# First-step weight preparation reordered, and operations moved inside the steps and the last part, of a fused RWKV-6 and FP4 FFN block

### Which function is being tuned?

```python
xn = layernorm(x)
# attention: 5 mixes, each x + (x_last - x) * (lambda + lora)
xm = xn + dxa * miu_x
miu = lambda_ + einsum('btfi,fic->fbtc', tanh(xm @ A_lora).reshape(b, t, 5, -1), B_lora)
w_in, k_in, v_in, r_in, g_in = xn[None] + dxa[None] * miu
k, v, r, g = k_in @ Wk.T, v_in @ Wv.T, r_in @ Wr.T, silu(g_in @ Wg.T)
w = td_miu + tanh(w_in @ td_A) @ td_B
# per head: y_t = r_t @ (S + u * k_t v_t);  S = exp(-exp(w_t)) * S + k_t v_t
attn = (groupnorm(y) * g) @ Wo.T
# FFN: fp4 scales each block of 16 by max|.|/6 and rounds to the FP4 grid
h = silu(fp4(xn) @ fp4(w_gate).T) * (fp4(xn) @ fp4(w_up).T)
out = x + attn + fp4(h) @ fp4(w_down).T
```

### Which lines change?

In the first step the four loads that the first matmuls need (identity, vectors, the two LoRA loads) are started from ACT under a semaphore of their own. SP loads the gate and up weights directly after the first input, in two transfers, ahead of the other constants. The weight operations of the first step are placed earlier in the lists of DVE, ACT, POOL and PE, and the wait for all constants moves from ahead of the first transposes to the first mix on PE.

In the later steps the layer-norm statistics of the next input are split: `head_sums` (four `bn_stats`) stays, and `head_stats` (the small combining operations) goes behind `head_norm`. On POOL `add_x_decay` and the K mix go ahead of `y_scale`, and `head_rstd` goes behind the V mix. The store of a step becomes two transfers: batch rows 0 to 2 without the wait for the last FFN row, and then row 3. In `finish` the copy `hidden(step, 2)` on ACT goes ahead of the third `hidden_abs` and of `affine`, and the last `ffn_round` on DVE goes ahead of `gated`.

```diff
-        s_const, s_raw = sem("s_const"), sem("s_raw")
+        s_early, s_const, s_gu0, s_gu1, s_raw = sem("s_early"), sem("s_const"), sem("s_gu0"), sem("s_gu1"), sem("s_raw")
         s_xl, s_store = [sem(f"s_xl{n}") for n in range(XBUFS)], sem("s_store")
...
         out_v = out.rearrange("b (c t) k -> c t b k", t=L)
-        CONST_LOADS = 18
+        EARLY_LOADS = 4
+        CONST_LOADS = 14
+        GU_EARLY = -(-2 * PIECE // C)
...
                 sp.wait_ge(s_att, through(step))
+                sp.dma_start(out_v[step, :, 0:B - 1], ot[:, 0:B - 1]).then_inc(s_store, 16)
                 sp.wait_ge(s_fo, through(step, 4))
-                sp.dma_start(out_v[step], ot).then_inc(s_store, 16)
+                sp.dma_start(out_v[step, :, B - 1:B], ot[:, B - 1:B]).then_inc(s_store, 16)
             load(0)
-
-            sp.dma_start(vec[:], vecs).then_inc(s_const, 16)
-            sp.dma_start(ident_sb, ident).then_inc(s_const, 16)
-            sp.dma_start(walora[:, :, 0:MIXES * R_LORA], w_lora.rearrange("(h p) c -> p h c", p=P)).then_inc(s_const, 16)
-            sp.dma_start(walora[:, :, P + R_LORA:P + HS],
-                         w_lora.rearrange("(h p) c -> p h c", p=P)[:, :, R_LORA * G_MIX:R_LORA * (G_MIX + 1)]).then_inc(s_const, 16)
+            gu_rows = w_gu.rearrange("(j p) c -> p j c", p=P)
+            gu_raw = raw[:, 0:4 * PIECE].rearrange("p (j c) -> p j c", c=C)
+            sp.dma_start(gu_raw[:, 0:GU_EARLY], gu_rows[:, 0:GU_EARLY]).then_inc(s_gu0, 16)
+            sp.dma_start(gu_raw[:, GU_EARLY:], gu_rows[:, GU_EARLY:]).then_inc(s_gu1, 16)
             for t, mixes in enumerate(LORA_AT):
...
             sp.dma_start(wproj[:].rearrange("p w h c -> p (w h) c"), w_proj.rearrange("(w p) c -> p w c", p=P)).then_inc(s_const, 16)
-            sp.dma_start(raw[:, 0:4 * PIECE].rearrange("p (j c) -> p j c", c=C), w_gu.rearrange("(j p) c -> p j c", p=P)).then_inc(s_raw, 16)
+            sp.dma_start(consts[:, 0:2 * HALVES], head_ones).then_inc(s_raw, 16)
             sp.dma_start(raw[:, 4 * PIECE:6 * PIECE].rearrange("p (j c) -> p j c", c=I), w_dn.rearrange("(j p) c -> p j c", p=P)).then_inc(s_raw, 16)
             sp.dma_start(masks_sb[:], masks).then_inc(s_raw, 16)
-            sp.dma_start(consts[:, 0:2 * HALVES], head_ones).then_inc(s_raw, 16)
             load(1)
...
                 store(step)
-            sp.wait_ge(s_store, 16 * CHUNKS)
+            sp.wait_ge(s_store, 32 * CHUNKS)
...
                     hidden_transposes(prev, 1)
+                else:
+                    weight_transposes(0)
                 pe.wait_ge(s_lh, through(step))
...
                     pe.wait_ge(s_xnt, through(step))
+                    pe.wait_ge(s_const, 16 * CONST_LOADS)
...
                     down(prev, 1)
+                else:
+                    weight_transposes(1)
...
                 if not tail:
-                    weight_transposes(0)
-                    weight_transposes(1)
+                    weight_transposes(2)
                 if tail:
...
                     gate_up(prev, 7)
-                else:
-                    weight_transposes(2)
                 if tail:
...
-            pe.wait_ge(s_const, 16 * CONST_LOADS)
+            pe.wait_ge(s_early, 16 * EARLY_LOADS)
             head_transposes(0)
...
                 if not tail:
-                    weight_abs(0)
                     weight_abs(1)
+                    weight_abs(2)
                 act.wait_ge(s_lora, through(step))
...
                     hidden(prev, 1)
+                else:
+                    weight_abs(3)
+                    weight_copy(0)
+                    weight_copy(1)
                 act.wait_ge(s_tda, through(step))
...
                 act.activation(tdh[:], pair[0][:, 0:N // 2], ACT.Tanh).then_inc(s_tdh, 1)
-                if not tail:
-                    weight_abs(2)
                 if tail:
...
                 if not tail:
+                    weight_copy(2)
+                    weight_abs(4)
                     head_abs(step)
-                    weight_abs(3)
-                    weight_copy(0)
-                    weight_copy(1)
                 if tail:
...
                 if not tail:
-                    weight_copy(2)
+                    weight_abs(5)
                 if tail:
...
                 act.copy(rr[:], pair[1][:].rearrange("p (n t) -> p n t", t=L)).then_inc(s_r, 1)
-                if not tail:
-                    weight_abs(4)
                 if tail:
...
                     hidden(prev, 3)
-                else:
-                    weight_abs(5)
...
                 silu(step, 7)
+                hidden(step, 2)
                 hidden_abs(step, 3)
                 affine(step)
-                hidden(step, 2)
                 hidden(step, 3)
...
+            act.dma_start(ident_sb, ident).then_inc(s_early, 16)
+            act.dma_start(vec[:], vecs).then_inc(s_early, 16)
+            act.dma_start(walora[:, :, 0:MIXES * R_LORA], w_lora.rearrange("(h p) c -> p h c", p=P)).then_inc(s_early, 16)
+            act.dma_start(walora[:, :, P + R_LORA:P + HS],
+                          w_lora.rearrange("(h p) c -> p h c", p=P)[:, :, R_LORA * G_MIX:R_LORA * (G_MIX + 1)]).then_inc(s_early, 16)
             act.wait_ge(s_pinit, 1)
             head_xn(0)
-            act.wait_ge(s_const, 16 * CONST_LOADS)
+            act.wait_ge(s_early, 16 * EARLY_LOADS)
+            weight_abs(0)
             head_xnt(0)
...
                 if n == 0:
-                    v.wait_ge(s_raw, 64)
+                    v.wait_ge(s_gu0, 16)
+                if n == 2:
+                    v.wait_ge(s_gu1, 16)
                 if n >= 2:
...
-            def head_stats(step):
+            def head_sums(step):
                 v.wait_ge(s_xl[step % XBUFS], through(step // XBUFS, 16))
...
                     v.bn_stats(lnst[:, b, :], xl[:, step % XBUFS, b, :]).then_inc(dve_own, dve_did.one())
+
+            def head_stats(step):
                 v.wait_ge(dve_own, dve_did.total())
...
                 if later(step):
-                    v.wait_ge(s_store, before(step, 16))
+                    v.wait_ge(s_store, before(step, 32))
                 v.tensor_tensor(ot, pair[1][:].rearrange("p (b c) -> p b c", b=B), xl[:, step % XBUFS], ALU.add).then_inc(s_att, 1)
...
                 weight_norm(0)
-                shift_mix(step)
                 weight_norm(1)
                 weight_round(0)
+                weight_round(1)
+                v.wait_ge(s_early, 16 * EARLY_LOADS)
+                shift_mix(step)
+                weight_norm(2)
+                weight_norm(3)
+                weight_round(2)
                 stream(step, W_MIX, 0, pair[0])
                 stream(step, K_MIX, 1, pair[1])
-                weight_round(1)
-                weight_norm(2)
+                weight_round(3)
+                weight_low(0)
+                v.wait_ge(s_raw, 48)
+                for h in range(HALVES):
+                    v.tensor_scalar(bonus_w[:, h, :], bonus_w[:, h, :], vec[:, U_BONUS + h:U_BONUS + h + 1], None, ALU.mult).then_inc(dve_own, dve_did.one())
+                weight_low(1)
                 stream(step, V_MIX, 2, pair[1])
-                weight_round(2)
+                weight_norm(4)
                 head_norm(step)
-                weight_norm(3)
+                weight_low(2)
+                weight_round(4)
+                stream(step, R_MIX, 3, pair[1])
                 head_round(step)
-                weight_round(3)
-                stream(step, R_MIX, 3, pair[1])
-                weight_low(0)
-                weight_low(1)
+                weight_norm(5)
                 stream(step, G_MIX, 4, pair[0])
-                weight_low(2)
                 decay_tree(step)
-                weight_norm(4)
+                weight_round(5)
                 products(step)
-                weight_round(4)
-                weight_norm(5)
-                weight_round(5)
...
                 if step + 1 < CHUNKS:
-                    head_stats(step + 1)
+                    head_sums(step + 1)
                 ffn_product(prev, 5)
...
                 head_norm(step)
+                if step + 1 < CHUNKS:
+                    head_stats(step + 1)
                 decay_tree(step)
...
                 ffn_scale(step, 3)
+                ffn_round(step, 3)
                 gated(step)
-                ffn_round(step, 3)
                 add_down(step, 2)
...
                 if not tail:
+                    head_sums(step + 1)
                     head_stats(step + 1)
...
             v.wait_ge(s_pinit, 1)
+            head_sums(0)
             head_stats(0)
-            v.wait_ge(s_const, 16 * CONST_LOADS)
-            v.wait_ge(s_raw, 64)
-            for h in range(HALVES):
-                v.tensor_scalar(bonus_w[:, h, :], bonus_w[:, h, :], vec[:, U_BONUS + h:U_BONUS + h + 1], None, ALU.mult).then_inc(dve_own, dve_did.one())
             first_front(0)
...
```

(14 more changed lines are left out.)

### What did one profiled run look like?

The page is one execution under the profiler, slowest core; times in us unless marked ns, Lnnn a source line. Parts: engine busy times, 40 slices in busy tenths (PEclk is TensorE's granted clock), DMA queues, the critical chain, the costliest instruction groups (busy, mean ns, idle before and its releaser), DMA issues.

```text
span 719.6 us, 16569 instructions
## 1 busy us (share of the span) xinstructions
PE 642.0 (89%) x7034; PEld 465.0 (65%) x7034; DVE 575.5 (80%) x919; ACT 314.7 (44%) x578; POOL 261.2 (36%) x160
## 2 busy tenths in 40 slices
PE   1358699899989999899989999899999999999977
PEld 0124587467946688377855688477865688576965
DVE  1479889887897789977898788987798878887782
ACT  1205365353826336262736426272645437352621
POOL 2154225531362414731262413731254312741150
PEclk9959899899998999899998999899998999999997
DMA  7300000000000100000000000001000000000000
GB/s 208 119 0 1 1 3 2 0 29 32 4 0 1 31 32 1 1 28 4 32 0 1 30 32 2 0 1 32 32 0 1 1 32 3 1 0 3 32 0 29
DMA packets 13545, 13.74 MB, mean 19 GB/s; under 512 B 1504, under 2 KB 13216, under 8 KB 13472
## 3 DMA queue, kind: packets, MB, share of 16 engines
q1 hardware_dynamic: 13472, 12.70, 5.5%
HBM read 8.50 MB, written 4.19 MB: 18 GB/s over the span
## 4 chain that ended last, share of the span: by engine, by line
PE 69%; DVE 16%; POOL 5%; issue 4%; SPq 2%; ACT 2%; DMA 1%; DVEq 0%; ACTq 0%; POOLq 0%
PE gu L348 14%; PE pair L339 12%; PE ft L381 10%; PE pair L417 7%; PE pair L328 4%; PE pair L447 4%; PE pair L559 4%; PE ft L374 3%; DVE gnst L1149 2%; PE pair L459 2%; PE pair L468 2%; DVE rk_all L1096 2%; DVE lns L979 2%; DVE lns L976 1%; POOL xx L1336 1%
## 5 line engine op out<-in xcount | busy, mean ns | idle before, releaser
L1347 POOL TENSOR_TENSOR raw<-hv,hsc 128x704 f32<-128x704 f32 x32 | 44.4, 1387 | 166.1 <-DVE hv L953 166.1
L381 PE MATMUL ft<-wdn,raw 128*128 128x256 f32 (+1 forms) x384 | 98.4, 399 | 4.5 <-ACT raw L767 3.9
L1341 POOL TENSOR_TENSOR xx<-xx,xnt 128x1024 f32<-128x1024 f32 x32 | 75.9, 2373 | 71.9 <-DVE xx L1030 71.9
L339 PE MATMUL pair<-xx,wproj 128*128 128x512 f32 x192 | 98.9, 670 | 0.6 <-POOL xx L1341 0.6
L348 PE MATMUL gu<-wgu_hi,xqt_hi 128*128 128x352 f32 x256 | 90.4, 353 | 1.7 <-DVE hv L1045 1.7
L381 PEld LDWEIGHTS ft<-wdn,raw 128*128 128x128 f32 (+1 forms) x384 | 70.1, 193 | 29.0 <-issue 10.9
L348 PE MATMUL gu<-wgu_hi,xqt_lo 128*128 128x352 f32 x256 | 83.3, 325 | 0.0
L348 PE MATMUL gu<-wgu_lo,xqt_hi 128*128 128x352 f32 x256 | 83.2, 325 | 0.0
L339 PEld LDWEIGHTS pair<-xx,wproj 128*128 128x128 f32 x192 | 40.7, 218 | 58.3 <-issue 58.3
L1096 DVE TENSOR_TENSOR rk_all<-rk_all,dt 128x1024 f32<-128x1024 f32 x48 | 58.9, 1227 | 23.5 <-PE pair L417 23.2
L740 ACT ACTIVATE sg<-gu 128x352 f32<-128x352 f32 x64 | 29.7, 464 | 89.8 <-PE gu L348 88.2
(11 more groups left out here) (152 smaller groups left out, 1272.5 us busy)
## 6 DMA issues: line engine op xcount, KB each, us to landing
xl<-in_x SPq DMA_DIRECT2D x8, 512.0 KB, 3.8
out<-raw SPq DMA_DIRECT2D x8, 512.0 KB, 2.8
raw<-in_w_gu SPq DMA_DIRECT2D x1, 1408.0 KB, 9.5
wproj<-in_w_proj SPq DMA_DIRECT2D x1, 1280.0 KB, 6.3
raw<-in_w_dn SPq DMA_DIRECT2D x1, 704.0 KB, 10.1
wblora<-in_b_lora SPq DMA_DIRECT2D x10, 32.0 KB, 1.9
walora<-in_w_lora SPq DMA_DIRECT2D x1, 160.0 KB, 3.1
wtdb<-in_td_b SPq DMA_DIRECT2D x2, 64.0 KB, 2.5
```

The costliest lines, as they stand in the source:

```text
L339: mm = pe.matmul(to[:, h * N:(h + 1) * N], wproj[:, w, k, h * P:(h + 1) * P], xx[:, f, k, :], start=(k == 0), stop=(k == HALVES - 1))
L381: mm = pe.matmul(dn, hxt[0:w, t, :], wdn[0:w, t, :], start=(t == 0), stop=(t == KT - 1))
L1341: pool.tensor_tensor(x3, x3, xnt0, ALU.add).then_inc(s_xx, 1)
L1347: pool.tensor_tensor(blocked(hx[:, b % 2, :]), row_blocks(b), bcast(hsc[:, b % 2, 0, :], BLOCK), ALU.mult).then_inc(s_hx, 1)
```

### How fast was the old version?

| | |
|---|---|
| time, median of 3 runs (lowest, highest) | 720.76 us (719.9, 721.91) |
| time of the profiled execution | 721.44 us |
| its span | 719.6 us |
| PE busy | 642.0 us, 89% |
| DVE busy | 575.5 us, 80% |
| ACT, POOL busy | 314.7 us, 261.2 us |
| mean granted TensorE clock | 0.947 of full speed |

### What happened to the run time?

Run time went down by 7.0%.

The changed kernel takes 670.52 us (median of 4 runs, 668.35 to 672.22) against 721.34 us (719.9 to 722.4, 4 runs) for the kernel before. The ratio is 0.9297, with a 95% interval from 0.9277 to 0.9316.

The account below looks back on a forecast made before the run. The prediction took PE to bound the later steps and a late-fed chain through DVE and POOL the first step. Its terms summed as 15 + 18 + 4 = 37 us, giving 684 us, range 673 to 699 us.

Parts of the forecast that it names:

- clock term: Later steps: a later matmul group runs at a lower clock after the wait; at full clock, up to 2 us more a step.
- Later steps: The steps after the first, bounded by PE: earlier decay mix and matmuls at full clock, counted as 18 us in all.
- the wait would vanish: Later steps: PE's 2.20 us wait for the decay mix goes; about 2.4 us in six steps, some 2 us in the seventh.
- First step: Gate and up weights loaded first, so the first mixing operation starts some 6 us sooner; the step gives about 15 us.
- 30 us was estimated: First step: the decay mix on POOL no longer queues behind weight scaling and starts at 30 us instead of 41.48 us.
- the first rescale at 65 to 70 us: First step: less weight work between the decays and the first rescale, expected at 65 to 70 us instead of 82.98 us.
- Last part: End of kernel: hidden copy ahead of the affine operations frees the third down product; with smaller last store about 4 us.
- The way to the other side: Later statistics release the next input too late, ScalarE delays the V copy 3 us a step: 730 us; slower 0.03.

### Why the prediction fell short: right causes, a clock term far too small

**The main cause.** The later steps gave 36 of the 49 us between the two profiled spans: six of them fell from 82.0 to 76.4 us, the seventh from 78.35 to 76.37 us. With the moves of the later steps alone the kernel took 685.19 us against 720.84 us. In each of the six, TensorE (PE) had stood idle for 2.20 us because the decay mix came late, and the projections behind it then ran at half clock. Two things were won together. Counted on PE, one step of 81.96 us became 76.43 us because PE worked 3.3 us less for the same matmuls (busy 78.79 before, 75.47 us after) and stood idle 2.2 us less (3.17 before, 0.96 us after). That the slow spell follows from the wait in these steps, and costs time by itself, an experiment shows: when five unused matmuls filled the wait of the old kernel in these steps, with the mixes as late as before, the clock stayed at 1.00 and each of the six steps took 79.65 us (706.44 us in all), 2.3 us less. Bringing the mixes earlier gives the other 3.2 us (79.65 to 76.43): while they come late, PE at full clock has to wait for them again, so part of the 3.3 us shows only with the earlier mixes.

**Later steps: forecast 18 us, measured 36 us. This is the step that failed.** That the wait would vanish was right, and so was the reason: two tiny VectorE operations and GpSimd's scaling of y stood ahead of the decay mix. Putting either of them back cost 1.5 to 1.6 us a step, and more in the one or two steps where the clock fell again (684.42 us in all with the scaling put back, 680.21 us with the statistics put back). The size of this term was right too: 2.4 us a step for the wait in six steps and 2 us in the seventh, where PE's idle time fell by 2.2 us and the seventh step by 2.0 us. The term that was mis-sized is the clock: the forecast called it "up to 2 us more" a step, but what is left of the 18 us for it is 1.6 us for all steps together, and PE's matmuls became 3.3 us a step shorter, 20 us in six. The rows of the old kernel would have given its size: the K projection took 5.05 us there, and 3.67 us in the seventh later step, where the clock did not fall; four stretches of 2 us at 0.66, 0.50, 0.50 and 0.64 of the clock had lost 3.4 us of work. Counted as likely, at 2 us in six steps, the term gives 12 us in place of 1.6, and the forecast moves from 684 to about 674 us. That the total was off by less than this part is luck: the first step gave 5 us less than forecast.

**First step: forecast 15 us, measured 9.7 us.** That VectorE (DVE) stood idle for 14.74 us behind the constant loads, and need not, was right: it now starts the weights at 7.22 us, and the decay mix follows at 33.45 us in place of 41.48 us (30 us was estimated). What failed here is the end, the first rescale at 65 to 70 us; it came at 74.79 us, where it had been at 82.98 us. The forecast had no term for VectorE operations that take longer in the new order. The same 108 operations of the first step took 76.68 us where they had taken 69.85 us, and from 43.3 to 70.2 us DVE had no gap: the second half of the rounding of the first input, now beside an operation of GpSimd, took 3.08 us where it had taken 1.23 us. The last projection then waited 3.10 us for the G mix and ran at a clock of 0.50, 6.68 us in place of the 3.67 us at full clock. That the clock would fall here too was not in the sum. How far it falls varies: in the two runs that undo one of the later steps' moves, whose first step is the same, this projection took 5.37 us, the first rescale came at 72.9 and 73.0 us, and the first step took 93.5 and 93.6 us, a gain of 11.6 us. These causes are read from the traces; the first step's part was not run by itself.

**Last part: forecast 4 us, measured 3.4 us.** The copy moved ahead of the affine operations and freed the third down product, as argued, but the near agreement is in part luck. Counted from the start of the last step's recurrence matmuls, the result of that product is added 4.8 us earlier. The product itself, at 0.54 of the clock before and at full after, takes 3.05 us in place of 5.53 us, which was not in the sum. The last store ends 1.2 us sooner behind the last addition. Some 2.5 us are lost in between, where PE newly waits 2.13 us for GpSimd and a projection takes 4.74 us in place of 3.62 us. The last part was not run by itself either; with the later steps' moves alone, the first step, the last part and the store together were left with 14.7 us.

**The way to the other side** was that the later statistics would release the next input too late and hold up ScalarE, to 730 us. No wait of PE came from it: after the change, PE's waits in the six steps are at most 0.3 us each.

### What carries over to other kernels?

When the tensor engine waits, read the granted clock in the stretch behind the wait as well, and price it: here a wait of 2.20 us was followed by 3.3 us more of matmul time, and 2.3 us a step came back when the wait was only filled with unused work. Small operations that nothing needs yet belong behind the one for which the bounding engine waits, on every engine that the chain passes through; here undoing one of two such moves, on two engines, cost 1.5 to 1.6 us in most steps, and without both a step was 5.5 us longer, since then the clock fell in all six steps and with one of them in place in one of six. Before moving work, check whether two engines will run side by side in the new order, because durations taken from the old order may not hold.

### What did the runs show of the hardware that was not expected?

In a later step of the kernel before, the granted clock fell from full (2.4 GHz) to half (1.2 GHz) after an idle wait of only 2.20 us, at about 458.6 us, and was back at full by 466 us, though PE was busy all the while from 460 us on. So it went in six steps of six. A wait of about that length did not always do it: in the first step, behind a wait of 2.00 us, the clock from 57 to 60 us was 1.00 in the run with the statistics put back and 0.50 in the run with the scaling put back, which have the same first step. Waits of 0.5 to 0.6 us a short time apart mostly did not bring it down, but sometimes did. In the run with the statistics put back one of six equal steps took 80.80 us, with waits of 0.46 and 0.57 us like the others; two of its windows:

```profile
350.00:353.00 3.00, 2.32 (x12) 0.72 (x12) 2.93 (x6) 0.38 (x1) 3.00 (x3) 0.89 0.00 0
353.00:356.00 3.00, 3.00 (x5) 1.18 (x4) 3.00 (x4) 0.79 (x1) 2.83 (x2) 0.50 0.00 0
```

The seventh later step, with waits of 0.61 and 0.57 us in the kernel before, ran at 1.00 there; with waits of 0.61 and 0.58 us in the run with the scaling put back it fell to 0.51. So the same program gets the slow spell in some steps and not in others. What decides it was not tested.

Operations on 128 x 4 elements took 1.76 and 1.87 us on VectorE, ten times their 0.17 us, and each ended with the GpSimd operation that ran beside it (453.69 and 453.66 us, 455.66 and 455.64 us). These GpSimd operations, in the kernel before:

```profile
451.75 1.91 POOL L1358 TENSOR_TENSOR yy<-yy,gns 128x1024 f32<-128x1024 f32 x1
...
453.74 1.90 POOL L1363 TENSOR_TENSOR yy<-yy,gns 128x1024 f32<-128x1024 f32 x1
```

The Trainium skill, SBUF — State Buffer, section "Who interferes with whom", states that VectorE's second pair of ports is shared with GpSimd under an exclusive lock, so that the later of two operations that need it is blocked until the first is done. This trace agrees: each of the two took as long as its neighbour had left, though it has only 4 elements a partition.
